# Graph attention on one core: when the second gather of an edge pair may start

**Trace summary.** The page is one execution under the profiler, slowest core; times in us unless marked ns, Lnnn a source line. Parts: engine busy times, 40 slices in busy tenths (PEclk is TensorE's granted clock), DMA queues, the critical chain, the costliest instruction groups (busy, mean ns, idle before and its releaser), DMA issues.

```text
span 1270.9 us, 15987 instructions
## 1 busy us (share of the span) xinstructions
PE 1086.4 (85%) x5003; PEld 790.8 (62%) x5023; DVE 1028.1 (81%) x1458; ACT 680.8 (54%) x1262; POOL 440.4 (35%) x412
## 2 busy tenths in 40 slices
PE   4979878576666765399999999699999999999998
PEld 2478456455444543255555555488888888889896
DVE  8999998877777878899999999876767769583934
ACT  5601300665655563488888888766554674232420
POOL 2071072665655656267776664000002100000000
PEclk9989989977887776599999999799999999999999
DMA  5000000666666668167676665400000211000002
GB/s 188 34 10 15 25 10 19 182 174 165 172 173 169 177 164 178 48 188 197 184 197 190 193 194 143 141 1 26 1 9 26 65 43 41 1 21 22 1 1 82
DMA packets 43436, 122.84 MB, mean 97 GB/s; under 512 B 7839, under 2 KB 8627, under 8 KB 43353
## 3 DMA queue, kind: packets, MB, share of 16 engines
q0 software_dynamic: 29184, 93.81, 28.0%
q1 hardware_dynamic: 14168, 27.98, 6.6%
HBM read 116.13 MB, written 5.59 MB: 96 GB/s over the span
## 4 chain that ended last, share of the span: by engine, by line
PE 64%; DVE 15%; ACT 7%; issue 5%; DMA 4%; another core or an unknown queue 3%; POOL 2%; SPq 1%; ACTq 0%; DVEq 0%; POOLq 0%
PE bank L764 11%; PE bank L856 11%; PE bank L816 8%; PE bank L802 8%; PE bank L775 7%; PE bank L872 7%; PE bank L655 5%; PE bank L706 4%; DMA arena<-left_table,arena 3%; ACT bank L1015 2%; POOL arena L573 2%; DVE counts L1257 2%; ACT arena L1000 1%; ACT hot_t L1005 1%
## 5 line engine op out<-in xcount | busy, mean ns | idle before, releaser
L573 POOL DMA_INDIRECT arena<-left_table,arena x352 | 360.7, 1025 | 226.7 <-issue 86.8
L764 PE MATMUL bank<-arena,hot 128*128 128x512 f32 x352 | 177.4, 620 | 4.0 <-DVE den_parts L1592 4.0
L706 PE MATMUL bank<-xr_hi,hot_t 128*128 x176 | 95.5, 543 | 85.6 <-ACT bank L1015 61.1
L1502 DVE SCALAR_TENSOR_TENSOR arena<-bank,arena 128x1024 f32<-128x1024 f32 x88 | 107.8, 1225 | 55.0 <-PE bank L706 30.1
L856 PE MATMUL bank<-counts_r,ns 128*128 128x512 f32 (+2 forms) x720 | 137.1, 349 | 0.0
L856 PEld LDWEIGHTS bank<-counts_r,ns 128*128 128x128 f32 x720 | 125.6, 188 | 10.4
L1042 ACT ACTIVATE counts<-bank 128x1280 f32 x88 | 108.9, 1238 | 39.3 <-issue 21.2
L775 PE MATMUL bank<-arena 128*128 128x512 bf16 (+1 forms) x508 | 109.1, 346 | 7.0 <-DVE arena L1600 3.8
L1504 DVE TENSOR_REDUCE arena<-arena 128x16 f32<-128x1024 f32 x88 | 107.4, 1220 | 3.0
L1588 DVE TENSOR_TENSOR arena<-arena 128x1024 f32<-128x1024 f32 x88 | 107.3, 1219 | 0.0
L1015 ACT ACTIVATE bank<-arena 128x1024 f32<-128x1024 f32 x88 | 90.2, 1025 | 29.8 <-DMA arena<-left_table,arena 26.7
(11 more groups left out here) (250 smaller groups left out, 2245.4 us busy)
## 6 DMA issues: line engine op xcount, KB each, us to landing
arena<-left_table,arena POOLq DMA_INDIRECT x352
arena<-in_x_dram SPq DMA_DIRECT2D x18, 256.0 KB, 4.9
arena<-in_L_gnn_W_dram SPq DMA_DIRECT2D x8, 512.0 KB
arena<-in_L_gnn_W_dram SPq DMA_DIRECT2D x2, 1536.0 KB, 10.9
arena<-in_L_gnn_W_dram SPq DMA_DIRECT2D x3, 1024.0 KB, 5.2
left_table<-arena SPq DMA_DIRECT2D x10, 260.0 KB, 2.0
out_dram<-state SPq DMA_DIRECT2D x9, 256.0 KB
arena<-in_L_gnn_Wl_dram SPq DMA_DIRECT2D x1, 1024.0 KB, 8.4
```

Of the source, the lines that this page charges most:

```text
L573: g.indirect_dma_start(out=gathered[n % DEPTH][:, i, :], out_offset=None, in_=left_table, in_offset=bass.IndirectOffsetOnAxis(ap=src_of[:, ...
L706: ins_ = t.matmul(bank[:, 2 * (n % ZRING) + i, :], mine, part[:, bass.ds(at, 1), :].rearrange("p b n -> p (b n)"), start=False, stop=(part ...
L764: t.matmul(bank[:, psum, :], as_float(hot[c % 4]), w[:, i, :], start=(i == 0), stop=(i == 1))
L1502: v.scalar_tensor_tensor(y, bank[:, at:at + 2, :], 0.0, over(att_relu, 1, 2), ALU.max, ALU.mult).then_inc(*rows_weighted.up())
```

**Old kernel.**

- median of 3 runs: 1276.6 us (1272.74 to 1277.34)
- profiled execution: 1272.93 us, span 1270.9 us
- granted TensorE clock, mean of the span: 0.922
- busy: TensorE matmul, VectorE, ScalarE, GpSimd: 1086.4, 1028.1, 680.8, 440.4 us
- gathers, both stages: 352
- moved by DMA: 122.84 MB

**Reference program.**

```python
xl = (x @ Wl).reshape(-1, HEADS, C)          # 8 heads of 64
xr = (x @ Wr).reshape(-1, HEADS, C)
h = jax.nn.leaky_relu(xl[src] + xr[dst], 0.2)
e = jnp.einsum('ehc,hc->eh', h, att)
m = jax.ops.segment_max(e, dst, num_segments=N_NODES)
ex = jnp.exp(e - m[dst])
denom = jax.ops.segment_sum(ex, dst, num_segments=N_NODES)
msg = (ex / (denom[dst] + 1e-16))[..., None] * xl[src]
out = jax.ops.segment_sum(msg, dst, num_segments=N_NODES)
```

**Patch.** One constant. `LEADS[i]` is the distance of gather `i` of a pair: gather `i` of pair `n` waits until the rows of pair `n - LEADS[i]` are added. Before, the first gather of a pair waited for the pair four back and the second for the pair three back; now both wait for the pair four back, so the second gather finds its condition met as soon as the first has.

```diff
     DEPTH = 6
 
-    LEADS = 4, 3
+    LEADS = 4, 4
     DEN = 2 * HEADS + 2
```

**Outcome.** Run time stayed within half a per cent, up by 0.38%.

The change made the kernel slower: 1284.87 us median of 34 runs (1271.72 to 1295.82) against 1277.41 us median of 34 runs of the kernel before (1272.21 to 1285.48), a ratio of 1.0038 with a 95% interval of 1.002 to 1.0056. The ratio is one of means and leaves out the six runs of the change from 1290.92 us up, which count as a slow state; with all 34 it is 1.0051 (1.0034 to 1.0068). The runs spread over 24 us, those of before over 13 us. The profiled execution took 1289.33 us, with a span of 1287.3 us and a mean granted TensorE clock of 0.921 (0.922 before). It is one of the longer ones and that of before, 1272.93 us, one of the shortest, so the two profiles are 16.4 us apart where the medians are 7.5 us apart: they show where time goes, and overstate how much.

A forecast was written before the change was run, and what follows sets the result against it. No engine is full in the score stage; VectorE and GpSimd nearly tie at about 2.5 to 2.7 us a pair, broken by waits. Half of 7 to 8 us less waiting, about 4 us off, gave 1272 us, between 1259 and 1285.

The forecast's parts named there:

- the wait for late data: Score stage: a third of ScalarE's 22.9 us wait for gathered data goes, 7 to 8 us.
- nothing is removed: Score stage: the change removes no work; it only lets the second gather of a pair start one pair earlier.
- all stages behind stay as they are: After the score stage: nothing changes.
- the standstill of all engines: Score stage: ScalarE held by something unknown, 20.4 us in 6 times, up to 4.5 us; the lead doesn't help it.
- the 1.025 us for a gather: Score stage: GpSimd issues two gathers per pair, 1.025 us each, some 0.3 us between; about 2.5 to 2.7 us a pair.
- The strongest rival: Score stage: traffic queued behind gathers lengthens standstills by half, some 10 us added, 1286 us; slower by over 0.5% had chance 0.25.
- the gain from earlier data: Score stage: half of the 7 to 8 us less waiting for gathered data reaches the stage's end, about 4 us off.

**Why the prediction was wrong.**

The prediction was 1272 us, 4 us faster, between 1259 and 1285 us, with a chance of 0.42 for a change within 0.5%. The kernel got slower, by a ratio of 1.0038 (1.002 to 1.0056) and, in 12 runs on a further chip, of 1.0058 (1.0028 to 1.0089). That the median, 1284.87 us, lies 0.13 us inside the range, and the first ratio within 0.5%, is luck: the sum had a gain in it and no cost.

**The main cause.** In the score stage, some 18 times, what TensorE has finished is seen by the other engines only microseconds later, and then all at once: its semaphore updates are held back while GpSimd issues gathers. I call this a hold. Most holds end 1.2 to 2.2 us after GpSimd's last gather, and GpSimd stops at the gate that `LEADS` sets. The looser gate admits one gather more, 1.25 us, before it stops. VectorE's idle time in holds, with its rows ready and nothing else to do, went from 27.3 us in 19 holds to 39.2 us in 18, in the profiled runs. Of the 11.9 us more, 6.0 us are one hold at the last pair, where the gathers of the message stage follow without this gate. In the means of 12 runs each on one chip the looser lead costs 2.6 us inside the stage (0.8 to 4.6), measured with the message stage's gathers made to wait for the last rows, and 4.8 us at its end (1.5 to 8.0), which is what that wait saves.

**What was right: the wait for late data shrinks.** The prediction took a third off the 22.9 us that ScalarE waited for gathered rows between 280 and 530 us. It fell to 12.3 us, by 10.6 us instead of 7 to 8 us. That nothing is removed, and that all stages behind stay as they are, was right as well: from the last score to the first message 30.0 us in both.

**The step that failed: that the standstill of all engines doesn't depend on the lead.** The prediction saw it in the waits, ScalarE held by something unknown for 20.4 us in 6 times, and set it aside as something that the lead "doesn't help". The lead decides when it ends, and so the sum lacked a term for longer standstills. With the change these waits are 33.2 us in 8 times. The trace of before would have shown it without an experiment: VectorE and GpSimd had waits of the same kind, 15.9 and 13.6 us; in each of the 19 holds GpSimd stands at its gate, and what it waits for there are rows whose update is held. With gates of three, four and three, four, and five pairs back, the gathers stood 2.5, 3.0, 3.5 and 4.5 pairs ahead when the holds ended (17 of 18 with the change, all of them with the others). A smaller slip is the 1.025 us for a gather, a mean over both stages; in the score stage it is 0.95 us, so GpSimd needs 2.5 us a pair.

**The strongest rival was right in sign, size and time, but not in its mechanism.** It said that a further transfer lengthens the standstills, 10 us, 1286 us. It put this down to traffic queued behind gathers. Bytes are not what does it: with half the bytes per gather the DMA share fell from 0.63 to about a third, the holds stayed, 24.4 us with leads 4, 3 and 29.6 us with 4, 4, and the looser lead still cost 5.0 us (0.4 to 9.8). In the 19 holds of before 4 to 16 packets of gathers were under way when the hold ended, so the queue was not empty; with half rows and leads 4, 3 it was empty already in 8 of 17. What is left is GpSimd's issuing itself or what goes with each gather whatever its size: made to pause before every third pair until its gathers had landed, GpSimd left no hold at all, and ScalarE saw every spread at once. That run was 3.1% slower all the same, since the pauses were 2.7 to 5.7 us long and ScalarE waited 114.8 us for data. Short pauses don't prevent a hold: with both gates three pairs back all 7 holds came two gathers after a pause of 0.4 to 0.8 us.

**A slower clock isn't the cause.** The mean granted clock of the span is 0.921 after and 0.922 before; from 240 to 480 us it is 0.80 and 0.79.

**Why the gain from earlier data didn't pay.** VectorE does 2.45 us of work per pair and GpSimd needs 2.5 us for the two gathers, so, as I read it, GpSimd hardly catches up once a gate has kept it back, and data come late. With both gates three pairs back there are only 7 holds, 10.0 us, but ScalarE waits 80.7 us for data; it took 0.9973 of the kernel before (0.9948 to 0.9998). The lead trades one wait for the other, and the change moved it to the side of the holds.

**Why the end costs.** The last gathers of the score stage are followed by those of the message stage. With the change the last gate of the score stage opens one pair earlier, with the rows of the pair fifth from last instead of fourth from last, and from there 12 more gathers of the message stage follow without a break. That this is why the end costs is my reading; what was measured is the following. Both profiled runs of the change had a hold at the last pair (6.0 and 2.6 us); the run of before, those of the other leads and the one of the change with half rows had none. With these gathers made to wait for the last rows, the change took 1278.56 us beside 1282.92 us without that wait. With leads 4, 3 the same wait gained nothing (0.9992 of before).

**What stays open.** Through what part of the chip the gathers hold back TensorE's updates, and why a hold begins in one run of gathers and not in the next. On a further chip the change with the message stage's gathers made to wait took 0.9924 of before (0.9891 to 0.9957), where the run above has 1.0006 (0.9979 to 1.0033); so the split between inside and end is that of one chip. Both gates at five pairs back cost no more than the change (1.0009 of before, 0.997 to 1.0048), although holds could last two gathers longer; VectorE stood still for 34.7 us in them, so a longer hold isn't a dearer one beyond some point, and why isn't shown.

The Trainium skill, Perfetto Trace Analysis, in the section on a DMA instruction by SWDGE (GPSIMD), says that the profiler's end of such an instruction is the end of descriptor generation, not of the data's movement. The traces agree: where GpSimd was made to wait until its last two gathers had landed, the next gather came 2.7 to 5.7 us after the last had ended by the profile. The Trainium skill, DMA: Bandwidth & Descriptors, in the anatomy of a DMA on the gpsimd path, fits 2.0 us plus the bytes over 436 GB/s; for the 266 KB of one gather (128 rows of 2,080 bytes) that is 2.6 us from the issue, an estimate from that page. Here it was 0.95 plus 3.5 us in the median of the 29 pauses, with another gather just ahead of it, and the measurement decides.

**What to carry to other kernels.**

A wait that the profile can't name is not thereby independent of the change: look at what each engine was doing when it ended, on several of them, before it is set aside. A gate that keeps a prefetching engine back can also be what ends a stall, so measure what a looser one does to the stalls beside what it does to late data. When runs of one kernel scatter by more than the effect, as the 24 us here, a single profile shows the mechanism and not the size; the size needs many runs on one chip, and a chip can have a level of its own: the message stage, behind the edits, took 262.3 to 262.7 us in the profiles of two chips and 267.3 to 269.2 us in the others.

**What the runs showed of the hardware.**

- Semaphore updates of TensorE can reach ScalarE, VectorE and GpSimd late by microseconds (ScalarE's last copy of targets 8.1 and 7.6 us in the two profiles of the change, a spread up to 5.5 us) while GpSimd issues indirect gathers back to back (0.95 us each, 0.30 us between), whether a gather moves 2,080 or 1,040 bytes per row. VectorE's and GpSimd's own work went on meanwhile.
- They came through 1.2 to 2.2 us after GpSimd's last gather in all 19 holds of before and 16 of the 18 of the change. The break doesn't have to be arranged: it comes when GpSimd itself waits for one of the held updates. A pause of 0.4 to 0.9 us does not keep a hold from starting within the next two gathers.
- Half the gathered bytes gave no measurable gain in time, 1.0015 of before (0.9985 to 1.0045).
